# Order of the value products and the score products within an attention step

## The edit

In every step of the attention stage the value products of three steps before are issued ahead of the step's score products instead of behind them. Nothing else is changed, neither on TensorE nor on another engine.

```diff
                     for t in range(WIN):
                         s = w * WIN + t
-                        score_step(b, s)
                         if s >= LAG:
                             pv_step(b, s - LAG)
                         elif not first:
                             pv_step(b - 1, STEPS + s - LAG)
+                        score_step(b, s)
                         if t < T_MS:
                             max_scores(b, w, t + WIN - T_MS)
```

## The computation

```python
q = (layernorm(x) @ Wq)   # (8, 512, 8 heads, 64)
k, v = context @ Wk, context @ Wv          # (8, 1024, 8 heads, 64)
attn = softmax(einsum('bihd,bjhd->bhij', q, k) * 64 ** -0.5)
x = x + tanh(g_xattn) * (einsum('bhij,bjhd->bihd', attn, v) @ Wo + bo)
x = x + tanh(g_ffn) * moe(layernorm(x))
```

## The kernel as it stood

| what | value |
|---|---|
| median of 3 runs | 1529.54 us (1528.89 to 1532.67) |
| the profiled execution's own time | 1531.84 us |
| its span | 1529.8 us |
| TensorE busy | 1460.2 us (95%) |
| GpSimd busy | 986.3 us (64%) |
| VectorE busy | 882.9 us (58%) |
| ScalarE busy | 874.7 us (57%) |
| attention, 60 to 1077 us: TensorE busy | 1002.99 of 1017 us |
| attention, 60 to 1077 us: GpSimd busy | 787.01 of 1017 us |

### Its profile

The page is one execution under the profiler, slowest core; times in us unless marked ns, Lnnn a source line. Parts: engine busy times, 40 slices in busy tenths (PEclk is TensorE's granted clock), DMA queues, the critical chain, the costliest instruction groups (busy, mean ns, idle before and its releaser), DMA issues. The chain is left out here.

```text
span 1529.8 us, 21143 instructions
## 1 busy us (share of the span) xinstructions
PE 1460.2 (95%) x6137; PEld 1087.3 (71%) x6137; DVE 882.9 (58%) x1415; ACT 874.7 (57%) x1626; POOL 986.3 (64%) x861
## 2 busy tenths in 40 slices
PE   3899999999999999999999999999779999999998
PEld 1677777777777777777777777777555767767655
DVE  5567666866776776677677768665332222222245
ACT  2488778768767866876787787687212222222221
POOL 3287578778858867886885887689425666444300
PEclk8799999999999999999999999999999999999999
DMA  5112113112312211221131121117742122212181
GB/s 137 28 28 68 36 43 102 45 29 56 90 31 60 84 49 29 84 77 29 42 97 36 43 74 45 29 37 240 196 125 63 63 66 66 66 63 66 42 308 66
DMA packets 56444, 112.35 MB, mean 73 GB/s; under 512 B 19844, under 2 KB 25476, under 8 KB 56080
## 3 DMA queue, kind: packets, MB, share of 16 engines
q1 hardware_dynamic: 39088, 79.20, 18.1%
q0 software_dynamic: 8992, 18.96, 3.9%
q10 hardware_dynamic: 8256, 12.86, 2.6%
HBM read 60.60 MB, written 25.08 MB: 56 GB/s over the span
## 5 line engine op out<-in xcount | busy, mean ns | idle before, releaser
L496 POOL TENSOR_TENSOR p_lo<-probs,p_hi 128x512 fp32r<-128x512 f32 x512 | 665.6, 1316 | 259.3 <-ACT p_hi L656 257.2
L972 DVE TENSOR_REDUCE mcol<-psMS 128x1 fp32r<-128x1024 f32 x256 | 313.3, 1224 | 152.8 <-PE psMS L1325 150.0
L654 ACT ACTIVATE probs<-bank 128x512 f32<-128x512 f32 x512 | 307.4, 600 | 143.6 <-PE bank L1353 131.8
L656 ACT ACTIVATE p_hi<-bank 128x512 fp32r<-128x512 f32 x512 | 305.1, 596 | 0.0
L1352 PE MATMUL bank<-q,k 128*128 128x512 f32 x512 | 224.4, 438 | 0.6
L1366 PE MATMUL bank<-p_hi,v_hi 128*128 128x512 f32 x512 | 204.7, 400 | 5.8 <-POOL p_lo L496 5.7
L1353 PE MATMUL bank<-q,k 128*128 128x512 f32 x512 | 202.2, 395 | 0.0
L1368 PE MATMUL bank<-p_lo,v_hi 128*128 128x512 f32 x512 | 201.5, 394 | 0.0
L1367 PE MATMUL bank<-p_hi,v_lo 128*128 128x512 f32 x512 | 200.5, 392 | 0.0
L1325 PE MATMUL psMS<-k,q 128*128 128x512 f32 x512 | 163.2, 400 | 7.9 <-DVE mcol L972 5.6
L571 POOL DMA_INDIRECT y_dram<-ys,id_i x72 | 70.6, 980 | 115.5 <-DVE ys L1218 113.1
(11 more groups left out here) (186 smaller groups left out, 2151.7 us busy)
## 6 DMA issues: line engine op xcount, KB each, us to landing
k<-k SPq DMA_DIRECT2D x64, 256.0 KB, 3.7
q<-q SPq DMA_DIRECT2D x64, 128.0 KB, 2.3
denp<-rden_dram SPq DMA_DIRECT2D x64, 128.0 KB, 2.9
w<-y_dram SPq DMA_DIRECT2D x16, 512.0 KB, 10.4
xb<-in_x SPq DMA_DIRECT2D x8, 512.0 KB, 4.3
xn_dram<-xn SPq DMA_DIRECT2D x8, 512.0 KB, 5.0
xn2T_dram<-xn2T SPq DMA_DIRECT2D x8, 512.0 KB, 3.3
sT<-xn2T_dram SPq DMA_DIRECT2D x8, 512.0 KB, 7.6
```

The costliest lines, as they stand in the source:

```text
L496: nc.gpsimd.tensor_tensor(p_lo[:, n % NP, :], probs[:, n % NB, :], p_hi[:, n % NP, :].bitcast(F32), ALU.subtract).then_inc(p_lo_ok, 1)
L654: nc.scalar.activation(probs[:, n % NB, :], psS[n % 2], ACT.Exp, scale=SCALE).then_inc(exp_done, 1)
L656: nc.scalar.activation(p_hi[:, n % NP, :], psS[n % 2], ACT.Exp, scale=SCALE).then_inc(p_hi_ok, 1)
L972: nc.vector.reduce_max(mcol[:, h % 2, t:t + 1], psMS[:], AX.X).then_inc(mx_done, 1)
```

## Forecast, written ahead of the run

The prediction took TensorE to bound the attention stage. Late low halves (8 to 25 us, taken as about 8) and output projections (some 3 us) made 11 us in all, hence 1540.5 us, likely between 1530 and 1555 us.

## Measured

The kernel now needs 0.98% more time.

The kernel after takes 1546.52 us (median; 1543.65 to 1548.13), the kernel before in the same comparison 1531.11 us. The ratio is 1.0098, 95% interval 1.0083 to 1.0114: slower by about 15 us. The profiled execution after took 1548.13 us, with a span of 1546.2 us.

What follows compares the result with a forecast made beforehand.

Steps and rivals of the forecast that it cites:

- The work is the same, and only waits can change.: Attention stage: no instruction added or removed, so the gain is at most the named waits, 6.0 and 5.7 us.
- The bound drawn from it: Attention stage on TensorE: the change can gain no more than the 6.0 us and 5.7 us of named waits.
- TensorE has 1.15 us less to do between a score and its value products.: Attention steps: value products wanted 0.46 us earlier, the next score 0.69 us later, so 1.15 us less TensorE work meanwhile.
- The wait grows by 0.5 to 1.15 us where GpSimd has run behind after other work.: Stretches after extra GpSimd work, where subtractions run back to back: TensorE's wait there grows by 0.5 to 1.15 us.
- Two to three such stretches in each element, 8 to 25 us: Low-half waits in 8 batch elements: two to three stretches each, about 8 to 25 us, many perhaps still with slack.
- The output products, wanted 0.69 us earlier, add some 3 us.: Output projections in the attention stage: wanted 0.69 us earlier 8 times, which may add some 3 us.
- The way to no loss: Projections directly behind scores: sooner ScalarE evictions shrink existing waits enough, giving 1528 us; chances: faster 0.10, the same 0.18.
- its likeliest case, 11 us: Whole kernel: 11 us slower in all, 1540.5 us, as many stretches still have slack; chance of slower 0.72.
- its two terms: Attention stage: low-half waits in GpSimd's busy stretches, 8 to 25 us, and output projections, some 3 us.

## Review

### Why the prediction was right, and where its sizes were off

The attention stage goes through each of 8 batch elements in four windows of 16 steps, and in each step TensorE needs, for its value products, the low half that GpSimd makes of an earlier step's exponentials by a subtraction. The main cause of the 15.4 us is that the change cut the slack of these low halves: in the second and third window of each element they now arrive after TensorE wants them, and the time lost so grew from 7.5 to 23.6 us. Two results show it. With value products four steps behind instead of three, in the same new order, the kernel took 1532.06 us, 0.16% over the kernel before, and no time was lost at these places. With GpSimd's subtraction cut to half of the columns, the new and the old order took 1518.71 and 1516.80 us, 1.9 us apart.

- *The work is the same, and only waits can change.* Right: TensorE was busy 1460.2 us before and 1460.8 us after. The bound drawn from it, a gain of no more than the few microseconds of waits that the profile names, was not tested, as no run that kept all the work was faster. But the named waits are a poor measure of it: of the 5.7 us for low halves before, 2.9 us lie at the end of the last element (behind 1045 us), and of the 6.0 us for the output projections' input 3.3 us lie behind the attention stage; and by the starts of the products, late low halves cost 7.5 us in the second and third windows alone.
- *TensorE has 1.15 us less to do between a score and its value products.* Right: at one place that can be followed in both traces, in the second window of the fourth element, it had 4.23 us of work there before and 3.02 us after.
- *The wait grows by 0.5 to 1.15 us where GpSimd has run behind after other work.* Right in kind: at that place, behind the reciprocal root of a layer norm, it went from 0.45 to 1.03 us. Averaged over the elements the places grew by 0.2 to 0.7 us.
- *Two to three such stretches in each element, 8 to 25 us, of which the forecast took about 8 because many would still have slack.* This term was mis-sized, by a factor of two (and three stretches of 1.15 us in 8 elements are 28 us, not 25). There are four such places in nearly every element, steps 9 and 15 of the second window and 12 and 15 of the third, which grew by 5.0, 3.6, 5.0 and 1.6 us in sum, and a small fifth at step 6 of the second window with 0.9 us: 16.1 us. Step 12 of the third window lost nothing before. There ScalarE's cast of the next element's context delays the exponentials, and the subtraction itself takes 2.04 us instead of 1.29 while VectorE works on the same context; the forecast had looked for extra GpSimd work only.
- *The output products, wanted 0.69 us earlier, add some 3 us.* About right: the first of them in each element lost 7.7 instead of 3.9 us, 3.8 us more. With the new order in the second and third window alone this was 3.5 us, so the growth was gone; with a lag of four steps it was 8.1 us; with the halved subtraction 4.3 us in the new order and nothing in the old one. So it comes from the position.
- *The way to no loss: projections directly behind the scores are evicted sooner, so existing waits shrink by as much as the new ones cost.* The first half happened: ScalarE's waits for the query projections fell from 36.8 to 21.6 us. But TensorE's trace names no wait for ScalarE in the attention stage. The waits that did shrink are others: at step 8 of the third window the scores, now behind the value products, no longer wait for VectorE's row of maxima (2.6 to 0.1 us); and the fourth windows became 2.8 us shorter in sum, which they also did, by 2.9 us, where they kept the old order, for a reason that no run shows. Together that is 5.3 us, about a quarter of what the new waits cost.

The windows grew by 14.6 us in sum, which is near the 15.4 us of the medians. The prediction had the direction and the mechanism. That its likeliest case, 11 us, came as near as this is in part luck: its two terms came to 19.9 us, of which it had put the first at half, and 5.3 us that its sum left out came back.

GpSimd's subtraction is the longest link of the chain from a score to its low half. The subtraction of 512 columns has a median of 1292 ns and that of 256 columns one of 736 ns, so a column costs 556 / 256 = 2.17 ns. The Trainium skill, GPSIMD Engine Reference, section 3.1, states about 2.6 cycles for each element of an operation with two inputs, at 1.2 GHz; by that, an estimate, a column takes 2.17 ns, and the trace agrees.

### What to carry to other kernels

An issue order on a saturated engine is also a set of deadlines: before moving a consumer ahead, count the engine's own work between producing a value and needing what others make of it, and compare it with the chain outside at its worst place, that is, behind any other work on every engine of the chain. If a position is wanted for other reasons, one more step of lag buys the slack back, at the price of what else is tied to the lag (here a projection that moved to another window, and 9.1 us of new waits for a PSUM bank). Do not read the slack from the waits that are there; places with no wait at all before can be the ones that break.

### What the runs showed of the hardware

After a wait, a value product costs more than the wait. In the undisturbed stream the weights of the next product are loaded while the last one runs, and products start 0.23 us apart (489.13 and 489.36 us in the kernel after; the second one's load starts at 489.14). The Trainium skill, TensorE: Matmul & The Clock Gate, section "Step-by-step: what each phase is for", describes this: the engine pulls weight loads ahead of matmuls in flight. Where the product waits for a low half, load and matmul start together (both at 493.64 us) and the next product follows 0.33 us later (493.97): 0.10 us on top.

GpSimd's subtraction takes longer while VectorE computes the low half of the next element's context. In seven of the eight elements the third window has two subtractions of 2.0 to 2.3 us instead of 1.29, before as well as after, and in both kernels all 14 overlap that instruction of VectorE, which there takes 1.2 to 3.1 us. That one engine holds up the other is a reading of these overlaps; no run took one of the two away.

The mean of a matmul's line also tells of what stands ahead of it. Before, the first score product had a mean of 438 ns and the first value product 400; after, they have 395 and 446, though both do the same work. The longer one is whichever comes after the other work of the step: with the halved subtraction, where waits are few, the value product has 438 ns in the new order and the score product 440 in the old one. In a comparison by lines the change looks like a gain of 22 us for one line and a loss of 24 us for the other, and most of that is neither.
